# An expert network's four 64x64 products move behind layer 1's tail, and one bias moves ahead of a copy

## The chip, the cores and the metric

The kernel runs on one core of a Trainium2 chip. The metric is the device time of one execution in microseconds (us).

## What is computed

A small vision tower with one block over 512 tokens (8 images of 64 patches) of width 192: patch embedding (768 inputs), attention with rotary positions and 12 heads, and a feed-forward part of 32 experts, of which each token goes to its best two. An expert has four layers, in float32:

```python
h = gelu(jnp.einsum('nd,edh->enh', xt, W1) + b1[:, None, :])      # 192 -> 512
h = gelu(jnp.einsum('enh,ehg->eng', h, W2) + b2[:, None, :])      # 512 -> 512
z = jnp.einsum('eng,egb->enb', h, W3) + b3[:, None, :]            # 512 -> 64
out_all = jnp.einsum('enb,ebo->eno', z, Wl) + bl[:, None, :]      # 64 -> 192
sel = jnp.take_along_axis(out_all.transpose(1, 0, 2), topk_idx[:, :, None], axis=1)
y = (sel * topk_w[:, :, None]).sum(axis=1)
```

## The kernel before

Up to about 65 us the kernel embeds, attends, normalizes and chooses experts. GpSimd scatters the normalized tokens into slots in HBM, 64 slots per expert. The rest, which is what the change touches, works on *units*: a unit is a pair of experts with 64 slots each, so that 128 partitions are full. There are 16 units and, at place 12 (XAT), one unit "alone": half a pair, for an expert that got more tokens than it has slots. That makes 17 places (PLACES). Each unit goes through these stages:

- rows_t (L1223, L1224): TensorE transposes the unit's rows; DVE copies them (rows_in, L801 to L805).
- layer_1: eight records of 128x64 products (L1292), then the tail of 64x64 products (L1297), for the 64 of 192 input channels that are left over. ACT copies the result (L564).
- hidden_t (L1307): four transposes; DVE adds the bias and writes to SBUF (add_bias, L810); ACT applies the GELU (L581). The same again for layer 2, whose GELU is L585.
- layer_2 (L1322): eight products of 512 columns, four k-parts for each of two experts. Each product stands in the trace as two records. ACT copies the result (L577).
- layer_3 (L1340): products with 64 columns into bank 5. DVE adds its bias and puts the result on the diagonal of zbd (bottle, L884).
- layer_4 (L1356): four 64x64 products from zbd, into banks 5 and 7. DVE copies them out in four pieces (results, L893), SP stores them to HBM (L315).

The order is written out by hand as a pipeline over steps k: TensorE does layer 2 of unit k, layer 4 of k-2, the first transposes of k+1, layer 1 of k+2, the second transposes of k, rows of k+3, layer 3 of k-1. DVE does the results of k-2, the first bias of k+1, the second of k, the rows of k+3 and the evacuation of layer 3 of k-1. Steps 2 to 9 run in hardware loops. In steps 10 to 12 DVE first builds one-hot matrices (L944, L947), which TensorE transposes at the end of the step (turn_hot) into bank 7, for adding up the results of the last units at the end (combine, L1409). In steps 15 and 16 (`early`) layer 4 is done within layer 2, behind its first k-part.

Layer 3 writes a part of bank 5 of which another part holds layer 4's output. So it waits until the results of the step are copied:

```python
pe.wait_ge(g2_done, u + 1)
if not (isinstance(u, int) and u == 0):
    pe.wait_ge(o_done, u)
```

A ring of four places holds the experts' weights. In step k SP waits for the results of unit k-2 (o_done), stores them, loads layer 3's weights of k+2 and layer 2's of k+4 (L257), waits for layer 1 of unit k+2, and loads the rows and layer 1's weights of k+6. The results of units 0 to 13 go to HBM; the last of them is stored in step 15. Then GpSimd gathers every token's results with eight indirect DMAs (L461), and DVE adds them up, weighted (add_picked, L979).

Of the kernel before, what the change touches and what calls it, by code (L numbers as in the profile page):

```python
# [67 lines left out]
def vit_layer(nc, xp_d, wt_d, proj_d, rows_d, consts_d, experts_d, biases_d, bl_d, out_d):  # L68
# [3 lines left out]
    with ctx:  # L72
# [10 lines left out]
        def const(i):  # L83
# [96 lines left out]
        pre1, pre2, hb1, hb2, h1T_, h2Ta = (  # L180
            xp[:].rearrange("p t k -> p (t k)")[:, i * HID:(i + 1) * HID] for i in range(6))
# [6 lines left out]
        bank = [ctx.enter_context(nc.psum_tensor(f"bank{i}", [P, 512], F32)) for i in range(8)]  # L188
# [50 lines left out]
        def unit_at(g, k):  # L239

            return g * RING + k, k % RING, g + k // RING
# [6 lines left out]
        LOOP_END = 2 + TURNS * RING  # L248
# [410 lines left out]
        def _(dve):  # L659
# [148 lines left out]
            def add_bias(u, pair, k, out, bank_, ready, done):  # L808
                dve.wait_ge(ready, u + 1)
                dve.tensor_tensor(out[:].rearrange("p (k s) -> p k s", s=CAP),  # L810
                                  bank_[:].rearrange("p (k s) -> p k s", s=CAP),
                                  pair_bias(pair, k).to_broadcast([P, 2 * HT, CAP]), ALU.add).then_inc(done, 1)

            def pair_bias(pair, k):
                return b12[:, bass.ds(pair, 1), k, :].rearrange("p u k -> p (u k)").unsqueeze(2)
# [52 lines left out]
            def add_bias_alone(u, at, k, out, bank_, ready, done):  # L868
                dve.wait_ge(ready, u + 1)
                own = biases[:, bass.ds(at + 2 * HT * k, 2 * HT)].rearrange("p (n j e) -> p j n e", n=2, e=2)[:, :, :, 0]  # L870
                dve.tensor_tensor(out[:, 0:NH].rearrange("p (j n s) -> p j n s", j=2, s=CAP),
                                  bank_[:, 0:NH].rearrange("p (j n s) -> p j n s", j=2, s=CAP),
                                  own.unsqueeze(3).to_broadcast([P, 2, 2, CAP]), ALU.add).then_inc(done, 1)

            def bottle_alone(u, at):
                dve.wait_ge(l3_ps, u + 1)
                dve.tensor_scalar(zbd[64:P, 64:P], bank[5][64:P, 0:CAP], b3_up[64:P, bass.ds(at, 1)], None, ALU.add)\
                    .then_inc(z_done, 1)
# [8 lines left out]
            def results(u, s, sent):  # L887
                dve.wait_ge(o_ps, u + 1)
                dve.wait_ge(s_ob[s], sent)
                for e in range(2):  # L890
                    q = slice(64 * e, 64 * e + 64)
                    for c in range(2):
                        last = dve.tensor_copy(ob[q, s, c * (D // 2):(c + 1) * (D // 2)],  # L893
                                               OUT_BY[e][64 * c:64 * c + 64, :])
                last.then_inc(o_done, 1)

            def results_alone(u, s, sent):
                dve.wait_ge(o_ps, u + 1)
                dve.wait_ge(s_ob[s], sent)
                dve.tensor_copy(ob[64:P, s, :], OUT[64:P, :]).then_inc(o_done, 1)  # L900

            def step(g, k, first=0, total=None, own=None):

                def has(ahead):
                    return total is None or first <= k + ahead < total

                def whose(ahead):
                    if not isinstance(g, int) or k + ahead < XAT:
                        return g * RING + k + ahead
                    return k + ahead - 1  # L910

                def alone(ahead):
                    return own is not None and k + ahead == XAT
                u = g * RING + k
                if has(-2):
                    _, s, turn = unit_at(g, k - 2)
                    results_alone(u - 2, s, turn * 16 + 1) if alone(-2) else results(u - 2, s, turn * 16 + 1)
                if total is not None and k == PLACES - 1:
                    add_picked(0)
                if alone(1):  # L920
                    add_bias_alone(u + 1, own[0], 0, hb1, bank[3], ta_ps, a1_done)
                elif has(1):
                    add_bias(u + 1, whose(1), 0, hb1, bank[3], ta_ps, a1_done)
                if alone(0):
                    add_bias_alone(u, own[0], 1, hb2, bank[4], tb_ps, a2_done)
                elif has(0):
                    add_bias(u, whose(0), 1, hb2, bank[4], tb_ps, a2_done)
                if has(3):
                    rows_in(u + 3, (k + 3) % 2)
                if alone(-1):  # L930
                    bottle_alone(u - 1, own[1])
                elif has(-1):
                    bottle(u - 1, whose(-1))
# [77 lines left out]
            with dve.Fori(0, TURNS) as g:  # L1011
                for k in range(2, 2 + RING):
                    step(g, k)
            dve.wait_ge(xlist_done, 1)
            own = (dve.value_load(x_b12[:, 0:1], min_val=0, max_val=4 * HT * (UNITS - 1) + 1),
                   dve.value_load(x_b3[:, 0:1], min_val=0, max_val=2 * UNITS - 1))
# [8 lines left out]
            with dve.If(extra > 1):  # L1025
# [3 lines left out]
                with dve.Fori(1, extra) as j:  # L1029
                    at_b12 = dve.value_load(x_b12[:, bass.ds(j, 1)], min_val=0, max_val=4 * HT * (UNITS - 1) + 1)  # L1030
                    at_b3 = dve.value_load(x_b3[:, bass.ds(j, 1)], min_val=0, max_val=2 * UNITS - 1)
                    u = j + UNITS
# [12 lines left out]
        def _(pe):  # L1045
# [237 lines left out]
            def layer_1(u, s, b, arrived):  # L1283
                if is_alone(u):
                    layer_1_alone(u, s, b, arrived, 1)
                    return
                pe.wait_ge(x_done, u + 1)
                pe.wait_ge(s_lo[s], arrived)
                pe.wait_ge(crossed_done, u + 1)
                for n in range(2):  # L1290
                    for e in range(2):
                        mm(HALF_1[n][64 * e:64 * e + 64, :], xm[:, b, 64 - 64 * e:P - 64 * e],  # L1292
                           w1(s, e)[:, n * NH:n * NH + NH], start=True, stop=False, skip_group_check=True)
                for e, n in ((0, 0), (1, 1), (1, 0), (0, 1)):
                    q = slice(64 * n, 64 * n + 64)
                    weights = ring[q, s, TAIL + n * NH:TAIL + n * NH + NH] if e == n else crossed[q, b, :]
                    last = mm(HALF_1[n][64 * e:64 * e + 64, :], xt[q, b, 64 * e:64 * e + 64], weights,  # L1297
                              start=False, stop=True, skip_group_check=True)
                last.then_inc(l1_ps, 1)
# [44 lines left out]
            def layer_4(u, s, bank_7_free=0):  # L1344
                if is_alone(u):
                    layer_4_alone(u, s, 1)
                    return
                if isinstance(u, int):
                    pe.wait_ge(z_done, u + 1)
                if bank_7_free:  # L1350
                    pe.wait_ge(hot_read, bank_7_free)
                for e in range(2):
                    q = slice(64 * e, 64 * e + 64)
                    for c in range(2):
                        w = WC - D + c * (D // 2)
                        last = mm(OUT_BY[e][64 * c:64 * c + 64, :], zbd[q, q], ring[q, s, w:w + D // 2], start=True, stop=True)  # L1356
                last.then_inc(o_ps, 1)

            def step(g, k, total=None):

                def has(ahead):
                    return total is None or 0 <= k + ahead < total

                def at(ahead):

                    u, s, turn = unit_at(g, k + ahead)
                    return u, s, turn * 16 + 16

                early = total is not None and k in (PLACES - 2, PLACES - 1)
                if has(0) and not (isinstance(g, int) and g + k == 0):  # L1370
                    layer_2(*at(0), within=(*at(-2)[:2], 0) if early else None, bottled=at(-2)[0] if has(-2) else None)
                if has(-2) and not early:
                    layer_4(*at(-2)[:2], k - LOOP_END if total is not None and k > LOOP_END else 0)
                if total is not None and k == PLACES - 1:
                    combine(0, 0)
                if has(1):
                    hidden_t(at(1)[0], pre1, bank[3], c1_done, ta_ps)
                if has(2):
                    u, s, arrived = at(2)
                    layer_1(u, s, s % 2, arrived)  # L1380
                if has(0):
                    hidden_t(at(0)[0], pre2, bank[4], c2_done, tb_ps)
                if has(3):
                    rows_t(*at(3))
                if has(-1):
                    u, s, arrived = at(-1)
                    layer_3(u, s, s % 2, arrived)
# [47 lines left out]
            u, s, turn = unit_at(0, PLACES - 1)  # L1435
# [9 lines left out]
            with pe.If(extra > 1):  # L1445
                with pe.Fori(1, extra) as j:
                    u = j + UNITS
# [75 lines left out]
```

## Time and profile before

| | |
|---|---|
| median of 3 runs | 235.32 us (234.65 to 236.71) |
| profiled execution | 234.37 us, of which the span of the trace is 232.5 us |
| TensorE busy (products) | 197.3 us, 85% |
| VectorE (DVE) busy | 130.3 us, 56% |
| ScalarE (ACT) busy | 85.9 us, 37% |
| read from HBM | 59.97 MB |

The profiled execution is one execution; its own time is 1.87 us longer than the span of its instructions. Times in the rows are microseconds from the span's start, and "L1322" is line 1322 of the kernel. PE is TensorE, PEld its weight loads, SPq the DMA issues of SyncE. A row `[2.46 <-PE bank L1356]` says that the engine stood still for 2.46 us ahead of it, until line 1356 was done. A matmul's end in the trace is modelled. Some matmul records are missing.

### The profile page before, as it was taken

The numbers are of one execution on the slowest core, as the hardware profiler recorded it, in microseconds if no ns is written. First come the engines' busy times: TensorE is split into PE (matmuls) and PEld (weight loads), VectorE is DVE, ScalarE is ACT, GpSimd is POOL, SyncE is SP. The second block draws the span as 40 slices with busy tenths as digits, with TensorE's granted clock in tenths as the row PEclk, the third lists the DMA queues.
The fourth block names the chain that finished last, engine by engine and source line by source line (L and its number), as shares of the span: only waits on it lengthen the run. The fifth ranks groups of instructions, "written<-read, shape, count | busy, mean of one in ns | idle before, by whom it ended". The sixth has DMA issues, their size and how long they took to land.

```text
span 232.5 us, 4389 instructions
## 1 busy us (share of the span) xinstructions
PE 197.3 (85%) x1562; PEld 122.3 (53%) x1564; DVE 130.3 (56%) x441; ACT 85.9 (37%) x215; POOL 49.3 (21%) x75
## 2 busy tenths in 40 slices
PE   7689979968959956099999999999999999999182
PEld 7567546746823422075566556655655645545062
DVE  0247996687378333054546544654798946654253
ACT  2124776545350330043354435443454254431000
POOL 8134110137600777600000000000000000027300
PEclk9999999995697995569999999999999999999859
DMA  5999999991151793196999999999999995202102
GB/s 182 308 443 419 388 408 410 436 348 62 68 157 67 243 384 121 54 358 222 421 426 401 416 428 423 329 388 405 430 413 399 434 417 228 79 25 62 40 0 70
DMA packets 19441, 65.75 MB, mean 283 GB/s; under 512 B 2339, under 2 KB 11617, under 8 KB 17246
## 3 DMA queue, kind: packets, MB, share of 16 engines
q1 hardware_dynamic: 17886, 63.32, 70.2%
q0 software_dynamic: 1536, 2.19, 3.2%
q8 instruction: 11, 0.18, 0.3%
q14 instruction: 8, 0.07, 0.1%
HBM read 59.97 MB, written 6.49 MB: 286 GB/s over the span
## 4 chain that ended last, share of the span: by engine, by line
PE 68%; another core or an unknown queue 10%; DVE 9%; issue 4%; DMA 4%; SPq 1%; ACT 1%; POOL 1%; DVEq 0%; POOLq 0%
PE bank L1322 24%; PE bank L1307 8%; PE bank L1340 6%; PE bank L1292 6%; PE bank L1297 4%; DMA xp<-in_xp 4%; PE bank L1356 2%; PE bank L1058 2%; PE bank L1409 2%; PE bank L1189 2%; PE bank L1191 1%; DVE xp L810 1%; PE bank L1077 1%; DVE wt L893 1%
## 5 line engine op out<-in xcount | busy, mean ns | idle before, releaser
L1322 PE MATMUL bank<-ring,xp 128*64 128x512 f32 x256 | 63.3, 617 | 1.4 <-ACT xp L581 1.4
L810 DVE TENSOR_TENSOR xp<-bank,biases 128x512 f32<-128x512 f32 x32 | 22.0, 691 | 32.5 <-PE bank L1307 17.0
L1322 PEld LDWEIGHTS bank<-ring,xp 128*64 128x64 f32 x256 | 27.5, 142 | 22.3 <-issue 12.8
L461 POOL DMA_INDIRECT qk_area<-results_d,sl x8 | 8.0, 999 | 111.8 <-issue 111.8
L893 DVE COPY wt<-bank 64x96 f32<-64x96 f32 x64 | 16.3, 255 | 26.3 <-PE bank L1356 25.5
L1307 PE MATMUL bank<-cst,xp 128*128 128x128 f32 x128 | 21.4, 291 | 7.8 <-ACT xp L577 6.5
L577 ACT ACTIVATE xp<-bank 128x512 f32<-128x512 f32 x16 | 9.6, 598 | 45.6 <-PE bank L1322 30.0
L1307 PEld LDWEIGHTS bank<-cst,xp 128*128 128x128 f32 x128 | 13.7, 142 | 18.2 <-ACT xp L577 8.0
L1292 PE MATMUL bank<-ring,wt 128*64 128x256 f32 x128 | 18.2, 407 | 3.8 <-issue 2.5
L581 ACT ACTIVATE xp<-xp 128x512 f32<-128x512 f32 x16 | 10.1, 631 | 23.8 <-DVE xp L810 23.8
L564 ACT ACTIVATE xp<-bank 128x256 f32<-128x256 f32 x32 | 10.3, 374 | 11.9 <-PE bank L1297 8.9
L1297 PE MATMUL bank<-crossed,xt 64*64 64x256 f32 x64 | 12.0, 415 | 1.6 <-issue 1.6
L1292 PEld LDWEIGHTS bank<-ring,wt 128*64 128x64 f32 x128 | 8.2, 141 | 9.6 <-issue 5.6
L884 DVE TENSOR_SCALAR zbd<-bank,biases 64x64 f32<-64x64 f32 x32 | 9.1, 283 | 7.3 <-remote 4.3
L1356 PEld LDWEIGHTS bank<-ring,zbd 64*64 64x64 f32 x128 | 3.5, 140 | 16.6 <-issue 9.7
L1058 PE MATMUL bank<-wt,xp 128*128 128x192 f32 x48 | 8.9, 335 | 3.3 <-DMA xp<-in_xp 2.9
L1356 PE MATMUL bank<-ring,zbd 64*64 64x96 f32 x128 | 6.7, 283 | 4.9 <-DVE zbd L884 4.9
L1297 PE MATMUL bank<-ring,xt 64*64 64x256 f32 x64 | 10.9, 418 | 0.0
L443 POOL DMA_INDIRECT slots_d<-xn,spill_sl x8 | 7.8, 973 | 13.8 <-DVE spill_sl L863 11.7
L1340 PE MATMUL bank<-xp,ring 128*64 128x64 f32 x128 | 9.0, 251 | 1.5 <-DVE wt L893 1.5
L1058 PEld LDWEIGHTS bank<-wt,xp 128*128 128x128 f32 x48 | 7.7, 190 | 4.3 <-DMA xp<-in_xp 3.5
L1340 PEld LDWEIGHTS bank<-xp,ring 128*64 128x64 f32 x128 | 7.8, 158 | 3.1 <-issue 3.1
(224 smaller groups left out, 342.7 us busy)
## 6 DMA issues: line engine op xcount, KB each, us to landing
ring<-in_experts SPq DMA_DIRECT2D x16, 2048.0 KB, 11.5
ring<-in_experts SPq DMA_DIRECT2D x16, 768.0 KB, 10.7
ring<-in_experts SPq DMA_DIRECT2D x16, 352.0 KB, 7.2
slots_d<-blank SPq DMA_DIRECT2D x2, 1536.0 KB, 22.9
xp<-in_xp SPq DMA_DIRECT2D x4, 384.0 KB, 7.5
kx<-slots_d SPq DMA_DIRECT2D x16, 96.0 KB, 8.8
results_d<-wt SPq DMA_DIRECT2D x14, 96.0 KB, 6.1
ring<-in_experts SPq DMA_DIRECT2D x1, 1024.0 KB
```

The source lines that it names most:

```text
L564: last = act.activation(pre1[:, n * NH:n * NH + NH], HALF_1[n], ACT.Copy)
L577: act.activation(pre2[:], bank[2][:], ACT.Copy).then_inc(c2_done, 1)
L581: act.activation(h1T_, hb1[:], ACT.Gelu).then_inc(g1_done, 1)
L810: dve.tensor_tensor(out[:].rearrange("p (k s) -> p k s", s=CAP), bank_[:].rearrange("p (k s) -> p k s", s=CAP), pair_bias(pair, k).to_broa ...
L893: last = dve.tensor_copy(ob[q, s, c * (D // 2):(c + 1) * (D // 2)], OUT_BY[e][64 * c:64 * c + 64, :])
L1058: last = mm(bank[t % 2][:, 0:D], xp[:, t, k * P:(k + 1) * P], wt[:, k, :], start=k == 0, stop=k == KT - 1)
L1292: mm(HALF_1[n][64 * e:64 * e + 64, :], xm[:, b, 64 - 64 * e:P - 64 * e], w1(s, e)[:, n * NH:n * NH + NH], start=True, stop=False, skip_gro ...
L1297: last = mm(HALF_1[n][64 * e:64 * e + 64, :], xt[q, b, 64 * e:64 * e + 64], weights, start=False, stop=True, skip_group_check=True)
L1307: last = tr(out_bank[:, k * P:(k + 1) * P], pre[:, k * P:(k + 1) * P], ident)
L1322: last = mm(bank[2][q, :], h1T[:, k, q], ring[:, s, c:c + HID], start=k == 0, stop=k == HT - 1)
L1340: last = mm(bank[5][q, 0:CAP], ring[:, s, c:c + BOT], h2T[b][:, k, q], start=k == 0, stop=k == HT - 1)
L1356: last = mm(OUT_BY[e][64 * c:64 * c + 64, :], zbd[q, q], ring[q, s, w:w + D // 2], start=True, stop=True)
```

## The change

On TensorE, layer 4 of a step (but not the early one of steps 15 and 16) is called behind layer 1 instead of behind layer 2. On DVE, adding the first bias comes ahead of copying layer 4's results, in every step. No instruction is added or removed.

```diff
--- before.py
+++ after.py
@@ -912,15 +912,15 @@
                 def alone(ahead):
                     return own is not None and k + ahead == XAT
                 u = g * RING + k
+                if alone(1):
+                    add_bias_alone(u + 1, own[0], 0, hb1, bank[3], ta_ps, a1_done)
+                elif has(1):
+                    add_bias(u + 1, whose(1), 0, hb1, bank[3], ta_ps, a1_done)
                 if has(-2):
                     _, s, turn = unit_at(g, k - 2)
                     results_alone(u - 2, s, turn * 16 + 1) if alone(-2) else results(u - 2, s, turn * 16 + 1)
                 if total is not None and k == PLACES - 1:
                     add_picked(0)
-                if alone(1):
-                    add_bias_alone(u + 1, own[0], 0, hb1, bank[3], ta_ps, a1_done)
-                elif has(1):
-                    add_bias(u + 1, whose(1), 0, hb1, bank[3], ta_ps, a1_done)
                 if alone(0):
                     add_bias_alone(u, own[0], 1, hb2, bank[4], tb_ps, a2_done)
                 elif has(0):
@@ -1369,8 +1369,6 @@
                 early = total is not None and k in (PLACES - 2, PLACES - 1)
                 if has(0) and not (isinstance(g, int) and g + k == 0):
                     layer_2(*at(0), within=(*at(-2)[:2], 0) if early else None, bottled=at(-2)[0] if has(-2) else None)
-                if has(-2) and not early:
-                    layer_4(*at(-2)[:2], k - LOOP_END if total is not None and k > LOOP_END else 0)
                 if total is not None and k == PLACES - 1:
                     combine(0, 0)
                 if has(1):
@@ -1378,6 +1376,8 @@
                 if has(2):
                     u, s, arrived = at(2)
                     layer_1(u, s, s % 2, arrived)
+                if has(-2) and not early:
+                    layer_4(*at(-2)[:2], k - LOOP_END if total is not None and k > LOOP_END else 0)
                 if has(0):
                     hidden_t(at(0)[0], pre2, bank[4], c2_done, tb_ps)
                 if has(3):
```

## Rows read from the trace of the kernel before

**Rows 1.** The page: busy tenths in 40 slices of 5.8 us.
```profile
PE   7689979968959956099999999999999999999182
...
PEclk9999999995697995569999999999999999999859
DMA  5999999991151793196999999999999995202102
```

**Rows 2.** The chain of waits, step 8: start us, us, what.
```profile
152.22 0.33 PE bank L1356 x8
...
154.74 0.59 PE bank L1307 x4
```

**Rows 3.** Timeline, step 8: start us, us, engine line op [idle before <-releaser].
```profile
152.15 0.40 PE L1356 MATMUL bank<-ring,zbd 64*64 64x96 f32 x8
...
152.48 0.66 PE L1307 MATMUL bank<-cst,xp 128*128 128x128 f32 x4
152.62 1.06 DVE L893 COPY wt<-bank 64x96 f32<-64x96 f32 x4 [2.46 <-PE bank L1356]
...
153.70 0.33 SPq L315 DMA_DIRECT2D results_d<-wt  x1
153.71 0.69 DVE L810 TENSOR_TENSOR xp<-bank,biases 128x512 f32<-128x512 f32 x1
...
154.08 0.14 PEld L1297 LDWEIGHTS bank<-ring,xt 64*64 64x64 f32 x2 [0.38 <-issue]
...
154.67 0.42 PEld L1307 LDWEIGHTS bank<-cst,xp 128*128 128x128 f32 x4 [0.39 <-issue]
...
155.47 0.79 PE L1340 MATMUL bank<-h2Tb,ring 128*64 128x64 f32 x13
...
161.36 0.33 SPq L315 DMA_DIRECT2D results_d<-wt  x1
```

**Rows 4.** Timeline, steps 10 and 12.
```profile
168.41 0.69 DVE L947 TENSOR_TENSOR kx<-kx 128x512 f32<-128x512 f32 x1
...
169.13 1.06 DVE L893 COPY wt<-bank 64x96 f32<-64x96 f32 x4
...
170.34 0.97 PE L1340 MATMUL bank<-h2Tb,ring 128*64 128x64 f32 x16
...
183.87 1.06 DVE L893 COPY wt<-bank 64x96 f32<-64x96 f32 x4
...
185.07 0.94 PE L1340 MATMUL bank<-h2Tb,ring 128*64 128x64 f32 x16
```

**Rows 5.** Timeline, step 14.
```profile
197.39 0.49 PE L1278 MATMUL bank<-ring,zbd 128*64 128x192 f32 x2
```

**Rows 6.** Timeline, step 15.
```profile
203.77 1.06 DVE L893 COPY wt<-bank 64x96 f32<-64x96 f32 x4
...
205.39 1.42 PE L1307 MATMUL bank<-cst,xp 128*128 128x128 f32 x8
...
206.09 1.46 DVE L810 TENSOR_TENSOR xp<-bank,biases 128x512 f32<-128x512 f32 x2 [1.26 <-PE bank L1307]
...
206.75 0.97 PE L1340 MATMUL bank<-xp,ring 128*64 128x64 f32 x16
...
207.49 1.00 POOL L461 DMA_INDIRECT qk_area<-results_d,sl  x1 [109.71 <-issue]
```

**Rows 7.** Timeline, tail.
```profile
216.61 1.00 POOL L461 DMA_INDIRECT qk_area<-results_d,sl  x1 [0.30 <-issue]
219.12 0.58 DVE L884 TENSOR_SCALAR zbd<-bank,biases 64x64 f32<-64x64 f32 x2 [4.31 <-remote]
...
220.63 1.06 DVE L893 COPY wt<-bank 64x96 f32<-64x96 f32 x4
...
221.84 1.57 PE L1340 MATMUL bank<-xp,ring 128*64 128x64 f32 x16 [1.49 <-DVE wt L893]
```

**Rows 8.** Loads of layer 2's weights: the view of that line.
```profile
DMA to landing us min/median/max: 7.6/11.5/20.5
```

## The prediction

> **What bounds the kernel now.** I read the page first. Counted from 0, slices 18 to 36 have TensorE busy nine tenths or more, at the full granted clock [rows 1]. The DMA engines look just as full, so the next question is which of the two sets the pace. The chain of waits answers it [rows 2]: between 152.22 and 155.33 us it consists of five TensorE pieces that touch each other (the first and the last are shown), layer 4, layer 1's transposes, layer 1 in two forms, layer 2's transposes, with no wait on a DMA. A step takes 161.36 - 153.70 = 7.66 us [rows 3], all of it TensorE. Weights land a median 11.5 us after issue, 20.5 us at the longest [rows 8]. Layer 2's weights are issued four steps ahead, that is some 30 us, so transfers have spare time here.
>
> The timeline of one step [rows 3] then shows what the change touches. Layer 4 of unit k-2 starts at 152.15. DVE copies its result out from 152.62 to 153.68, and SP stores it from 153.70. Layer 3 of unit k-1 starts at 155.47. In the code layer 3 waits for exactly those copies (o_done), because it writes the PSUM bank that they read. Now the copies end 1.79 us before layer 3 wants to start, so that wait costs nothing. This spare time is what the change spends.
>
> **The change part by part: a plain step.** TensorE's work stays the same, only its order moves.
>
> First, what is saved. Layer 4 leaves its place, where it held 0.33 us of the chain [rows 2], so layer 1's transposes start at 152.15 instead of 152.48. It comes back right behind layer 1's tail, which has the same 64x64 shape. In rows 3 the second transposes start at 154.67, and all between moves 0.33 earlier. Nothing in the listed rows gives the price of one change of shape alone, so I bound it: not below nothing, and not over layer 4's whole 0.33 us, since its 8 products must be paid. I take half, 0.15. The saving then moves the natural start of layer 3 from 155.47 to about 155.32.
>
> That a change of shape costs something is seen in the weight loads: they stay ahead of the products within a group, but stand idle 0.38 us before the first one of layer 1's 64x64 tail and 0.39 us before the transposes behind it [rows 3]. The Trainium skill, TensorEngine Tiling (Array Packing), section Key Properties, says that changing the tiling mode drains the engine. By that rule alone the move is a gain, because one change of mode per step goes.
>
> Second, what is added. With layer 4 gone, layer 1's tail ends 0.33 earlier, and layer 4 starts at about 154.67 - 0.33 - 0.10 = 154.24, where the 0.10 is an estimate of the gap ahead of the second transposes (0 to 0.15, part of the same half of 0.33). The time from layer 4's start to the copies' start is 152.62 - 152.15 = 0.47 us, and the copies take 1.06 [rows 3]. So they end at 154.24 + 0.47 + 1.06 = 155.77. Layer 3 follows the end of copies that it waits for by 221.84 - (220.63 + 1.06) = 0.15 us [rows 7]. It starts at 155.92 at the latest; without the drain layer 4 can be up to 0.07 shorter, which gives 155.85. Against 155.47 a step loses 0.38 to 0.45 us. I take 0.40; the bounds are 0.30 (a release within 0.05) and 0.55 (TensorE refills slowly after standing still). Nothing hides this: layer 2 of the next unit is queued behind the waiting layer 3 on TensorE, and ACT's copy of layer 2 behind that. Steps 2 to 9 are plain: 8 x 0.40 = 3.2 us.
>
> DVE's first bias now goes ahead of the copies. In a plain step that costs nothing: its transposes end near 152.8, it runs 0.69 us [rows 3] and is over by 153.7, before layer 4 has begun. That the first GELU gets its input some 0.8 us sooner brings nothing, since layer 2 needs it only after layer 3.
>
> Also at nothing: the copies' end moves by 155.77 - 153.68 = 2.1 us, so SP's store, the load of layer 3's weights (k+2), that of layer 2's (k+4), and behind them on the same queue the rows and layer 1's weights (k+6) go out about 2 us later. The cover is the 30 us minus at most 20.5 us of rows 8 for the largest, and the others have as many steps. If that cover were gone it would cost up to 2 us once, not per step. GpSimd has nothing queued that waits for this until the tail. DVE's second bias, row copies and evacuation of layer 3 move by about 0.4 us, as layer 3 does; of layer 2 only the last of its four k-parts needs that evacuation, and it comes over 2 us later still.
>
> **Steps 10 to 14** [rows 4]. In steps 10 to 12 DVE builds one-hot matrices ahead of its step. In step 10 the last of that ends at 168.41 + 0.69 = 169.10, and the copies follow at 169.13. Now 0.69 of bias goes between: copies 169.82 to 170.88, layer 3 at about 171.05 instead of 170.34, +0.72. Step 12 has the same pattern (copies at 183.87, at once behind the one-hot work; layer 3 at 185.07): 183.87 + 0.69 + 1.06 + 0.15 + 0.03 = 185.80, +0.73. In steps 11 and 13 layer 4's copies again start as soon as layer 4 is done: 0.40 each. In step 14 layer 4 is the single 128x64 product at 197.39 [rows 5], of the same shape as layer 2 before it and not as layer 1's tail; there the move adds a change of shape (+0.15), and its one short copy is in time. Sum: 0.72 + 0.40 + 0.73 + 0.40 + 0.15 = 2.4 us.
>
> **Step 15 and the tail** [rows 6, 7]. Here layer 4 already stands inside layer 2 and stays. But DVE's order changes too: the copies ran at 203.77 to 204.83, under layer 2, and the bias waits for transposes that start at 205.39 and runs from 206.09. Now the copies stand behind it: 206.81 to 207.87. Two things wait. Layer 3 at 206.75 moves to 207.87 + 0.15 = 208.02, +1.27. And the last store moves by 206.81 - 203.77 = 3.04, with GpSimd's eight gathers, which start at 207.49 when that store has landed, one every 1.3 us to 216.61 + 1.00. The tail hangs on them: TensorE and DVE stand still until 219.12, 1.5 us after the last gather's instruction, though layer 3's records end long before. If the tail keeps its form it moves by 3.04. TensorE gets about 1.8 us more room ahead of that hold and may do one item more in it, worth up to 0.9. So 2.1 to 3.04, I take 2.6, bounds 1.3 (only layer 3's delay counts) and 3.6.
>
> Sum: 3.2 + 2.4 + 2.6 = 8.2 us. The profiled execution took 234.37 us for its span of 232.5, so it becomes 242.6; the median of the runs shown is 0.95 above it, and I predict 243.5.
>
> **The rivals.**
> (a) The wait does not bite. If the copies end before 155.32, layer 3 starts on time and only the saved change of shape is left, in 12 steps -0.15 x 12 = -1.8 us, with the tail's +2.6: 236.1, no slower than before within 1%. It decides at 155.77 - 155.32 = 0.45 us: so much shorter would layer 4's end, the release or the 1.06 us of copies have to be. For it: TensorE's records are modelled at their ends. Against: the copies' start and end are DVE's own rows. The skill's rule on tiling above speaks for this side.
> (b) The hold in the tail goes. If TensorE's stand until 219.12 does not return when the gathers come later, 4 to 5 us of it are gained, and layer 3's work is done before: 3.2 + 2.4 + 1.3 - 4.5 = +2.4, 237.7. For it: nothing in the code makes TensorE wait for the gathers. Against: it ends at 219.12, 1.5 us after the last gather's instruction [rows 7], about when that gather's data can have landed.
> (c) The granted clock falls. It stood at 0.5 to 0.6 of full, the lower of its two levels, in slices 15 to 17, around a slice in which TensorE had nothing to do [rows 1]. One step of 7.66 us at 1.2 instead of 2.4 GHz costs up to 7.7 us more: 251 and above. Against: slices 5 and 8, with TensorE busy 7 and 6 tenths, kept full clock, and a step with 0.4 us of idle time is 95% busy.
>
> **Chances.** Forecast 0.80, (a) 0.07, (b) 0.09, (c) 0.04. The forecast's own bounds are 10 x 0.30 + 2 x 0.6 + 0 + 1.3 = 5.5 and 10 x 0.55 + 2 x 0.85 + 0.3 + 3.6 = 11.1, or 240.8 to 246.4; downward I reach 1.8 further toward (b). The range is 239.0 to 246.8. A measurement of this kernel tells a change from none at about 1%. Faster by more than that takes (a) and (b) together: 0.03. Within 1%: 0.07. Slower: 0.90.
>
> **What the profile would show.** In a plain step layer 4 right behind layer 1's tail; the copies ending about 0.45 us after the point at which layer 3 could start; layer 3 idle before, released by the copies' line; a step of 8.06 us. In step 15 the store about 3 us later relative to layer 2's end. I would be wrong if TensorE shows no idle time ahead of layer 3, or if the gathers' shift does not reach the end.

## The result and the profile after

| | before | after |
|---|---|---|
| median of 10 runs each, same chip | 234.49 us (231.64 to 236.71) | 240.07 us (237.42 to 242.38) |
| profiled execution | 234.37 us, span 232.5 us | 240.80 us, span 239.0 us |
| TensorE busy (products) | 197.3 us | 197.2 us |

The ratio after to before is 1.0245 (95% interval 1.0176 to 1.0314): the change costs some 5.7 us. Some executions are disturbed and take some per cent longer: the ratios here and below leave them out, the medians do not, and the profiles of experiments 2, 3, 4 and 7 are of such executions, so that their totals can't be set against the others. TensorE does the same work; the time came as standing still. The two strings of the page stand beside [rows 1]: eights and sevens where nines stood in the second half, and a clock that stays at full there.

```profile
PE   8589978968769962299999999999989899979273
...
PEclk9999999995688987579999999999999999999957
```

To put the difference in its place I cut both spans at the ends of layer 2's last records for units 2, 10 and 15.

| stretch | before | after | difference |
|---|---|---|---|
| start to layer 2 of unit 2 | 106.2 | 107.3 | +1.1 |
| steps 2 to 9 (8 steps) | 61.37 | 64.63 | +3.26 |
| steps 10 to 14 | 37.93 | 39.98 | +2.05 |
| from layer 2 of unit 15 to the end | 27.07 | 27.08 | 0.0 |

(Spans stand rounded to 0.1 us in the text.)

The first stretch isn't touched by the change. It took from 104.3 to 110.3 us in the profiles of this study, in kernels that have it alike, so one profile's total can't be compared more finely than that; the other stretches can. The steps lost 5.3 us, nearly the whole difference of the medians, and the tail nothing.

The steps didn't all lose alike. Cut at the end of each unit's layer 2, steps 2 to 9 lost 0.45, 0.35, 0.35, 0.61, 0.45, 0.35, 0.35 and 0.35 us. The hardware loop runs twice over four steps, and the three that lost more are the first step of each turn and the seam between the turns. The other five are the plain step, from 7.66 to 8.00 us.

The timeline of the step that answers to [rows 3] (start, us, engine, line, tiles, in brackets the idle time before and its releaser):

```profile
155.84 0.66 PE L1307 MATMUL bank<-cst,xp 128*128 128x128 f32 x4
...
156.64 0.69 DVE L810 TENSOR_TENSOR xp<-bank,biases 128x512 f32<-128x512 f32 x1 [2.88 <-PE bank L1307]
...
157.92 0.35 PE L1356 MATMUL bank<-ring,zbd 64*64 64x96 f32 x8
...
158.19 0.66 PE L1307 MATMUL bank<-cst,xp 128*128 128x128 f32 x4
158.33 1.06 DVE L893 COPY wt<-bank 64x96 f32<-64x96 f32 x4 [1.00 <-PE bank L1356]
...
159.41 0.33 SPq L315 DMA_DIRECT2D results_d<-wt  x1
...
159.53 0.76 PE L1340 MATMUL bank<-h2Tb,ring 128*64 128x64 f32 x13 [0.47 <-DVE wt L893]
...
163.84 0.66 PE L1307 MATMUL bank<-cst,xp 128*128 128x128 f32 x4
```

Read it from the bottom. The step takes 163.84 - 155.84 = 8.00 us instead of 7.66. Layer 3 (L1340) carries a wait that it didn't have, on DVE's copies (L893). They end at 158.33 + 1.06 = 159.39, layer 3 starts 0.14 later. They start 0.41 us after layer 4, which now stands behind layer 1's tail. In [rows 3] the second transposes start 0.80 us ahead of layer 3; here 158.19 + 0.80 = 158.99, so layer 3 is 0.54 us late. The first bias (L810) is over at 157.33, before layer 4 starts: DVE's order costs nothing here.

The chain of waits says the same (start, us, what). Where [rows 2] had only TensorE, DVE's copies are now a link of it, four with short pauses; the first and the last are shown.

```profile
158.10 0.21 PE bank L1356 x6
158.31 0.02 issue
158.33 0.25 DVE wt L893
...
159.13 0.27 DVE wt L893
159.40 0.14 issue
159.53 0.48 PE bank L1340 x5
```

And the view of all waits counts it (us in total, times, longest). Of it 5.9 us are eleven waits ahead of step 15, 1.15 us are in step 15 and 3.4 us in the tail. In the trace of before this pair of lines had 1.5 us, once, in the tail.

```profile
PE bank L1340 <- DVE wt L893: 10.5, 13, 3.4
```

Step 10, which answers to [rows 4]: the bias slips in between the one-hot work (L947) and the copies, and layer 3 waits 0.69 us.

```profile
172.79 0.69 DVE L947 TENSOR_TENSOR kx<-kx 128x512 f32<-128x512 f32 x1
...
173.52 0.69 DVE L810 TENSOR_TENSOR xp<-bank,biases 128x512 f32<-128x512 f32 x1
...
174.13 1.05 DVE L893 COPY wt<-bank 64x96 f32<-64x96 f32 x4
...
175.32 0.94 PE L1340 MATMUL bank<-h2Tb,ring 128*64 128x64 f32 x16 [0.69 <-DVE wt L893]
```

Step 15, which answers to [rows 6]. Layer 2 of unit 15 ends at 211.89. The store (L315) starts 2.38 us behind that; before, it started 0.60 us ahead of it. Layer 3 waits 1.15 us.

```profile
211.82 1.42 PE L1307 MATMUL bank<-cst,xp 128*128 128x128 f32 x8
...
213.19 1.05 DVE L893 COPY wt<-bank 64x96 f32<-64x96 f32 x4
...
214.27 0.33 SPq L315 DMA_DIRECT2D results_d<-wt  x1
...
214.38 0.76 PE L1340 MATMUL bank<-xp,ring 128*64 128x64 f32 x13 [1.15 <-DVE wt L893]
```

The tail, which answers to [rows 7]:

```profile
222.25 0.87 DVE L979 SCALAR_TENSOR_TENSOR prob<-qk_area,w,prob 128x192 f32<-128x192 f32 x2 [4.62 <-DMA qk_area<-results_d,sl]
...
223.78 0.57 DVE L884 TENSOR_SCALAR zbd<-bank,biases 64x64 f32<-64x64 f32 x2
...
227.01 1.06 DVE L893 COPY wt<-bank 64x96 f32<-64x96 f32 x4 [0.66 <-remote]
227.53 1.00 POOL L461 DMA_INDIRECT qk_area<-results_d,sl  x1 [0.30 <-issue]
228.22 1.57 PE L1340 MATMUL bank<-xp,ring 128*64 128x64 f32 x16 [3.42 <-DVE wt L893]
```

Counted from the end of layer 2 of unit 15 (205.46 before, 211.89 after), the last gather starts at +15.6 instead of +11.2, the copies of unit 15 (L893) at +15.1 instead of +15.2, and the last layer 3 at +16.3 instead of +16.4. So the gathers moved by 4.4 us (the store by 3.0, and it took longer to land), and what follows TensorE's hold didn't move. DVE stood still 4.31 us ahead of L884 [rows 7]; now it stands still 4.62 us ahead of L979, for the gathers' data, and finds L884's input ready when that is over. The hold now shows behind layer 4: its records end at 224.80, and the copies of its result start at 227.01. Experiments 9 and 12 come back to it.

### The profile page after: what moved, and what is told of

Its sections match the earlier page's. It is cut to its first block, busy times and chain, and to the rows that moved or that the text cites. A ratio compares the mean times of both kernels' runs of the same rounds, so it can differ in the third digit from the quotient of the medians.

```text
span 239.0 us, 4391 instructions
## 1 busy us (share of the span) xinstructions
PE 197.2 (83%) x1562; PEld 124.6 (52%) x1564; DVE 130.2 (54%) x441; ACT 87.1 (36%) x215; POOL 49.5 (21%) x75
## 4 chain that ended last, share of the span: by engine, by line
PE 55%; DVE 17%; issue 8%; another core or an unknown queue 8%; DMA 6%; SPq 1%; POOL 1%; ACT 1%; DVEq 1%; POOLq 0%
PE bank L1322 20%; PE bank L1292 5%; DVE wt L893 5%; PE bank L1340 5%; DMA xp<-in_xp 4%; PE bank L1307 4%; PE bank L1297 3%; DVE xp L810 2%; PE bank L1409 2%; PE bank L1058 2%; DVE kx L944 2%; PE bank L1189 2%; DMA qk_area<-results_d,sl 1%; PE bank L1191 1%
## 5 line engine op out<-in xcount | busy, mean ns | idle before, releaser
L810 DVE TENSOR_TENSOR xp<-bank,biases 128x512 f32<-128x512 f32 x32 | 22.1, 691 | 50.2 <-PE bank L1307 34.1
L1322 PEld LDWEIGHTS bank<-ring,xp 128*64 128x64 f32 x256 | 27.8, 142 | 22.5 <-issue 12.9
L1307 PEld LDWEIGHTS bank<-cst,xp 128*128 128x128 f32 x128 | 13.7, 143 | 24.4 <-issue 11.6
L893 DVE COPY wt<-bank 64x96 f32<-64x96 f32 x64 | 16.3, 254 | 13.1 <-PE bank L1356 11.8
L564 ACT ACTIVATE xp<-bank 128x256 f32<-128x256 f32 x32 | 10.5, 380 | 15.1 <-PE bank L1297 11.2
L581 ACT ACTIVATE xp<-xp 128x512 f32<-128x512 f32 x16 | 10.1, 630 | 14.4 <-DVE xp L810 14.4
L1340 PE MATMUL bank<-xp,ring 128*64 128x64 f32 x128 | 8.8, 250 | 6.9 <-DVE wt L893 6.9
L1340 PEld LDWEIGHTS bank<-xp,ring 128*64 128x64 f32 x128 | 7.8, 158 | 8.7 <-issue 8.7
L1297 PE MATMUL bank<-ring,xt 64*64 64x256 f32 x64 | 10.9, 418 | 0.0
L884 DVE TENSOR_SCALAR zbd<-bank,biases 64x64 f32<-64x64 f32 x32 | 9.0, 283 | 3.3 <-PE bank L1340 2.7
L1340 PE MATMUL bank<-h2Tb,ring 128*64 128x64 f32 x128 | 7.5, 227 | 3.6 <-DVE wt L893 3.6
L585 ACT ACTIVATE xp<-xp 128x512 f32<-128x512 f32 x8 | 5.0, 630 | 12.5 <-DVE xp L810 8.5
```

The source lines that it names most:

```text
L564: last = act.activation(pre1[:, n * NH:n * NH + NH], HALF_1[n], ACT.Copy)
L581: act.activation(h1T_, hb1[:], ACT.Gelu).then_inc(g1_done, 1)
L884: last = dve.tensor_scalar(zbd[q, q], bank[5][q, 0:CAP], b3[q, bass.ds(pair, 1)], None, ALU.add)
L1307: last = tr(out_bank[:, k * P:(k + 1) * P], pre[:, k * P:(k + 1) * P], ident)
L1322: last = mm(bank[2][q, :], h1T[:, k, q], ring[:, s, c:c + HID], start=k == 0, stop=k == HT - 1)
L1340: last = mm(bank[5][q, 0:CAP], ring[:, s, c:c + BOT], h2T[b][:, k, q], start=k == 0, stop=k == HT - 1)
```

## Experiments

Times in the text are medians, each against the kernel before on the same chip. The medians of before in the runs beside them were 234.47 us (1 to 4), 232.78 us (5 to 8), 236.06 us (9 and 10) and 233.50 us (11 and 12). Stretches are those of the table above.

**1. TensorE's half of the change alone.** As the second hunk of the change: layer 4 behind layer 1, DVE's order as before.

> TensorE's order as in the change, DVE's as before. If layer 3's wait for the copied results is what costs, the copies still end where they do in the changed kernel, and now the first bias (0.69 us) and GELU (0.63 us) come behind them: layer 2 of the next unit, which started 0.7 us behind the copies, has to wait about 0.75 us more in each step, 8.7 to 8.8 us a step against 8.00. The tail is that of before. In all 7 to 9 us slower than the changed kernel, 246 to 249 us. If the order on DVE does not matter (rival), it stays at the changed kernel's 240.

Measured: 245.65 us, ratio 1.0374 (1.0275 to 1.0472). Steps 2 to 9 took 69.50 us (8.67 a plain step), steps 10 to 14 41.32, the tail 26.42. The steps alone are 11.5 us over before, 4.9%, and the medians differ by 4.8%; the ratio is the lowest of the three figures.

```profile
160.44 1.06 DVE L893 COPY wt<-bank 64x96 f32<-64x96 f32 x4 [4.64 <-PE bank L1356]
...
161.53 1.29 DVE L810 TENSOR_TENSOR xp<-bank,biases 128x512 f32<-128x512 f32 x2
161.65 0.94 PE L1340 MATMUL bank<-h2Tb,ring 128*64 128x64 f32 x16 [0.47 <-DVE wt L893]
...
162.26 0.63 ACT L581 ACTIVATE xp<-xp 128x512 f32<-128x512 f32 x1 [3.61 <-DVE xp L810]
...
163.03 1.51 PE L1322 MATMUL bank<-ring,xp 128*64 128x512 f32 x6 [0.45 <-ACT xp L581]
```

Layer 3's wait is the same 0.47 us. A second one comes behind it: the first bias stands behind the copies, its GELU (L581) behind that, and layer 2 waits for the GELU. So the two halves of the change don't add up: with the reordering on TensorE in place, the one on DVE takes away about half of what it costs in the steps, 11.5 us against 5.3 in the changed kernel.

**2. DVE's half alone.** As the first hunk of the change: the bias ahead of the copies, layer 4 as before.

> DVE's order as in the change, TensorE's as before. Plain steps keep 7.66 us, since the copies end near 155.0 of step 8 and layer 3 starts at 155.5. Steps 10 and 12 lose 0.7 us each, step 15 loses 1.2 us and the last store moves 3.0 us later. With the tail's net of 0 to 2.6 us that is 1.4 to 4.0 us over before. Rival: the whole loss of the change comes from DVE's order, 5.5 us over before.

Measured: 235.78 us, ratio 1.0049 (0.9993 to 1.0105). Steps 2 to 9 took 61.26 us, 10 to 14 39.11 (+1.2: step 10 +0.56, step 12 +0.61), the tail 28.05 (+1.0). In a plain step the copies end at 155.57 and layer 3 starts at 156.11 without a wait:

```profile
154.52 1.05 DVE L893 COPY wt<-bank 64x96 f32<-64x96 f32 x4
...
156.11 0.56 PE L1340 MATMUL bank<-h2Tb,ring 128*64 128x64 f32 x7
```

**3. DVE's order changed in step 15 alone.** This isolates the term that I had priced at 2.6 us.

```diff
+                bias_first = total is not None and k == PLACES - 2
+                if bias_first:
+                    first_bias()
                 if has(-2):
...
+                if not bias_first:
+                    first_bias()
```

> The kernel before, with DVE's new order in step 15 alone. The store of unit 13 is 3.0 us later relative to layer 2 of unit 15, and layer 3 of unit 14 1.2 us later. If the predicted tail holds (the gathers are what the end hangs on), it is 2.1 to 3.0 us slower than before; if the tail gives the delay back, as the changed kernel's profile suggests, 0 to 1 us. Rival: the tail is the main loss, 4 us or more.

Measured: 233.82 us, ratio 1.0020 (0.9973 to 1.0067). The store came 2.38 us behind layer 2 of unit 15, as in the changed kernel, and the tail took 28.4 us. By the ratio the term is worth 0.5 us, with -0.6 to 1.6 allowed; 2.6 is out.

**4. The change without its part in step 15.** The same edit with `bias_first = not (total is not None and k == PLACES - 2)`, on the changed kernel.

> The changed kernel, with DVE's old order in step 15 alone. Plain steps stay at 8.00 us. The store of unit 13 comes 3 us earlier relative to layer 2 of unit 15. Faster than the changed kernel by as much as e3 is slower than before: 2.1 to 3.0 us by the predicted tail, 0 to 1 us if the tail gives the delay back.

Measured: 238.73 us, ratio 1.0197 (1.0115 to 1.0278), against 1.0245 for the whole change. Steps 64.62 and 39.99 us as in the changed kernel, the store back at -0.61 us from the end of layer 2 of unit 15, the tail 27.26. The loss is there without the part in step 15: the steps' 5.3 us are 2.3% and lie inside the interval. Whether step 15 adds anything these two intervals, which overlap, don't tell. With the new order in step 15 the tails of this study were 27.1, 28.1, 28.4, 27.2 and 26.9 us, with the old one 27.1, 26.4, 27.3, 27.0, 27.3 and 26.8 (kernels with their gathers where they were): means 27.5 and 27.0. Without the profiles of experiments 2, 3, 4 and 7 the means are 27.2 and 26.9.

**5. The change, with layer 3's result in another bank.** In the loops and up to unit 14 layer 3 writes a free part of bank 1, and waits for what reads that bank, not for the copies. Outside the loops layer 1, which shares the bank, waits for DVE to have evacuated layer 3's result (not shown).

```diff
+        def z3(u, extra=False):
+            in_1 = u <= PLACES - 3 if isinstance(u, int) else not extra
+            return bank[1][:, NH:NH + CAP] if in_1 else bank[5][:, 0:CAP]
...
-                if not (isinstance(u, int) and u == 0):
+                if isinstance(u, int) and u > PLACES - 3:
                     pe.wait_ge(o_done, u)
+                else:
+                    pe.wait_ge(c1_done, min(u + 4, PLACES) if isinstance(u, int) else u + 4)
```

> The changed kernel, with layer 3's output in the free half of bank 1 (for units 0 to 14), so that it waits for ACT's copy of layer 1 and no longer for DVE's copies of layer 4. If that wait is the whole cost and the saved change of shape is real, layer 3 starts 0.54 us earlier and a plain step falls from 8.00 us to 7.46, 0.2 below before's 7.66; with steps 10, 12 and 15 that is 8 us less than the changed kernel, 231 to 233 us, 1% faster than before. Rival 1: layer 4 behind layer 1's tail costs time by itself; the step stays at 7.7 or above. Rival 2: the price is the later loads on SP's queue, and the step stays near 8.0.

Measured: 235.91 us, ratio 1.0161 (1.0101 to 1.0220). I expected a gain and got a loss. In a plain step the wait is gone and the step takes 7.49 us; layer 3 starts while the copies still run:

```profile
160.38 1.06 DVE L897 COPY wt<-bank 64x96 f32<-64x96 f32 x4 [1.00 <-PE bank L1367]
...
161.05 0.79 PE L1351 MATMUL bank<-xp,ring 128*64 128x64 f32 x13
```

Steps 2 to 9 gained 1.4 us (59.95). Steps 10 to 14 lost 2.2 (40.14), since bank 1 brought waits of its own, on ACT's copies of layer 1 (1.6 and 1.1 us, once each), which there stand behind a late GELU. That leaves 2 to 3 us of the measured loss that this profile doesn't show; its execution, 234.65 us, was the second lowest of six. This part stays open.

**6. The same other bank in the kernel before.**

> Control for e5: the kernel before with the same move of layer 3's output. Nothing is gained, since layer 3 did not wait there; ACT's copy of layer 1 ends at 155.61 of step 8, 0.14 us behind layer 3's start at 155.47, so a step gets 0.1 to 0.3 us longer, 1 to 4 us in all. Rival: bank 5 was in some way slow by itself, and it gets faster than before.

Measured: 244.11 us, ratio 1.0533 (1.0470 to 1.0596), far beyond what I expected. Steps 63.82 and 44.03 us. Here the bias comes late on DVE, the GELU after it, and ACT's copy of layer 1 (L568 and, for the single expert, L595) behind both:

```profile
163.53 0.63 ACT L585 ACTIVATE xp<-xp 128x512 f32<-128x512 f32 x1 [1.58 <-DVE xp L814]
164.07 0.64 ACT L568 ACTIVATE xp<-bank 128x256 f32<-128x256 f32 x2
...
164.85 0.76 PE L1351 MATMUL bank<-xp,ring 128*64 128x64 f32 x13 [0.21 <-ACT xp L568]
...
174.07 1.06 PE L1351 MATMUL bank<-h2Tb,ring 128*64 128x64 f32 x16 [1.97 <-ACT xp L595]
```

Experiments 5 and 6 took one wait away and put in another. Their totals can't price the first one; the next can.

**7. The change, with layer 3 waiting for the half of the copies that concerns it.** Of the four pieces two lie in bank 5, where layer 3 writes, and two in bank 7. A semaphore for each pair.

```diff
-                last.then_inc(o_done, 1)
+                    last.then_inc(o5_done if e == 0 else o_done, 1)
...
-                if not (isinstance(u, int) and u == 0):
-                    pe.wait_ge(o_done, u)
+                if isinstance(u, int) and u > XAT:
+                    pe.wait_ge(o_done, u) if u == XAT + 1 else pe.wait_ge(o5_done, u - 1)
+                elif not (isinstance(u, int) and u == 0):
+                    pe.wait_ge(o5_done, u)
```

> The changed kernel, with a semaphore of its own after the first two of the four copies, those that read bank 5; layer 3 waits for that one. The release comes 0.53 us sooner against a wait of 0.54, so in plain steps the stall is gone or below 0.05 us: 7.46 to 7.5 us a step. In steps 10, 12 and 15 0.35, 0.35 and 0.7 us of waiting stay. In all 232 to 234 us. Rival: the loss is not the wait for the copies, and the step stays at 8.0.

Measured: 233.73 us, ratio 1.0033 (0.9987 to 1.0079). The orders on TensorE and on DVE are those of the changed kernel; only the wait is shorter, and what is left of the 2.45% can't be told from nothing.

```profile
156.34 0.34 PE L1359 MATMUL bank<-ring,zbd 64*64 64x96 f32 x8
...
156.75 1.08 DVE L894 COPY wt<-bank 64x96 f32<-64x96 f32 x4 [1.00 <-PE bank L1359]
...
157.42 0.39 PE L1343 MATMUL bank<-h2Tb,ring 128*64 128x64 f32 x3
```

Layer 3 starts 157.42 - 156.61 = 0.81 us behind the second transposes (L1308 here, at 156.61), its natural place, with no wait, before the copies end at 157.83. SP's store, and the loads of weights queued behind it, still wait for all four copies, so the later loads aren't what the change costs. The plain step takes 7.49 us: 0.51 less than 8.00, and 0.17 less than the 7.66 of before. The first number is the price of the wait, the second what the move saves. Steps 2 to 9 took 60.24 us, 1.1 under before. Steps 10 to 14 took 38.63, still 0.7 over before (0.25 in step 10, 0.47 in steps 11 and 12, -0.17 in step 13, 0.15 in step 14), the tail 26.85.

**8. Experiment 5 with DVE's old order in step 15.**

> e5 with DVE's old order in step 15 alone: the last store 3 us sooner. If the tail gives that back anyway, the same as e5 within 1 us; by the predicted tail 2 to 3 us faster than e5.

Measured: 237.22 us, ratio 1.0216 (1.0161 to 1.0271). Steps 60.19 and 40.14 us, the store at -0.61, the tail 27.33 against 27.23. Moving the store back 3 us gained nothing here either; the medians went the other way by 1.3 us, with intervals that overlap.

**9. The kernel before without the gathers.** GpSimd writes one element in place of each pair of indirect DMAs, so DVE doesn't wait for data. The results of units 0 to 13 are left out of the output; DVE's adding is still done, on whatever the buffer holds.

```diff
             for t in range(TILES):
-                for k in range(2):
-                    pool.indirect_dma_start(picked[:, t, k, :], None, results_d,
...
+                done(pool.memset(scratch[:], 0.0), s_pick[t])
```

> The kernel before without GpSimd's eight gathers at the end: each is replaced by a small memset, and the results of units 0 to 13 are left out of the output (zeros are added). In the tail of before TensorE signals layer 3 of unit 15 13.6 us behind layer 2 of unit 15, though its records end at 8.5. If the gathers hold it, the signal comes at 8.5 to 9 and the tail shrinks by about 5 us, 229 to 230 us. If it is something else (rival: fetching of instructions, the clock), the signal stays at 13 to 14 and the time falls by under 1 us.

Measured: 229.65 us, ratio 0.9769 (0.9631 to 0.9906). The tail took 21.01 us instead of 27.07.

```profile
212.33 0.97 PE L1336 MATMUL bank<-h2Tb,ring 128*64 128x64 f32 x16
213.33 0.58 DVE L880 TENSOR_SCALAR zbd<-bank,biases 64x64 f32<-64x64 f32 x2
214.07 0.40 PE L1352 MATMUL bank<-ring,zbd 64*64 64x96 f32 x8
214.85 1.06 DVE L889 COPY wt<-bank 64x96 f32<-64x96 f32 x4
216.06 0.94 PE L1336 MATMUL bank<-xp,ring 128*64 128x64 f32 x16 [1.59 <-DVE wt L889]
```

DVE's L880 (L884 elsewhere) follows layer 3's records at once. In the kernel before, the same layer 3 has its records at 213.00 to 213.97, but DVE starts on them at 219.12 [rows 7], 5.15 us later, released by what the row calls "remote". The semaphore events in the trace tell which side is late: TensorE's signal for this layer 3 is recorded at 219.09, 5.12 us behind the records' end, and DVE starts 0.03 behind the signal. With the gathers gone, the signal comes 0.02 us behind the records. So what the gathers hold is TensorE or its signal, not DVE.

**10. The same, with DVE's order of step 15 changed.** It leaves out what 9 does.

> e9 with DVE's new order in step 15. Without gathers the late store costs nothing, and what stays is layer 3 of unit 14 starting 1.2 us later. If the tail of before gave delays back only because TensorE is held there by the gathers, this is 1.2 us slower than e9. If the tail has other slack, it is the same as e9.

Measured: 227.30 us, ratio 0.9643 (0.9516 to 0.9769). The tail took 21.91 us, 0.90 more than in 9, about layer 3's own delay of 1.10 that this trace shows on TensorE. In these two profiles the delay does reach the end once the hold is gone. The medians of four runs each lie the other way, by 2.35 us, with intervals that overlap, so they don't bear it out.

**11. The change only where it gains.** Experiment 7, with layer 4 behind layer 1 and the bias ahead only in the loops and in steps 11 and 13.

```diff
+                bias_first = total is None or k in (11, 13)
...
+                behind_1 = total is None or k in (11, 13)
```

> The changed order, with the early semaphore of e7, only where it paid there: steps 2 to 9, 11 and 13; before's order on both engines in steps 10, 12, 14 and 15. Steps of 7.49 us against 7.66 in 8 steps and 0.16 us in each of two more give 1.3 + 0.3 = 1.6 us less than before, 0.7%, with before's tail. If that is right it is the fastest of all; rival: steps at the borders between the two orders lose what the others gain, and it equals before.

Measured: 234.09 us against 233.50, ratio 0.9963 (0.9917 to 1.0009). Steps 60.11 and 38.15 us, the tail 26.84: 1.3 us under the stretches of before. The measurement doesn't tell it from no change.

**12. The kernel before with the gathers later.** One wait more on GpSimd: the gathers start after the copies of unit 14.

```diff
+            pool.wait_ge(o_done, PLACES - 2)
             for t in range(TILES):
```

> The kernel before, with one more wait on GpSimd: its eight gathers start only when the results of unit 14 are copied, 5.2 us behind layer 2 of unit 15 instead of 2.0; nothing else moves. By my prediction the tail hangs on the gathers and the end moves by 3.0 us. If the tail has slack in another form, 0 to 1 us.

Measured: 232.70 us, ratio 0.9935 (0.9892 to 0.9978), the fastest kernel of the study that computes the whole. The tail took 25.62 us, 1.45 less, though the gathers start 3.5 us later.

```profile
209.12 1.01 POOL L462 DMA_INDIRECT qk_area<-results_d,sl  x1 [110.38 <-DVE wt L894]
...
213.02 0.87 DVE L980 SCALAR_TENSOR_TENSOR prob<-qk_area,w,prob 128x192 f32<-128x192 f32 x2 [4.77 <-DMA qk_area<-results_d,sl]
...
214.53 0.57 DVE L885 TENSOR_SCALAR zbd<-bank,biases 64x64 f32<-64x64 f32 x2
215.16 0.40 PE L1357 MATMUL bank<-ring,zbd 64*64 64x96 f32 x8 [2.21 <-DVE zbd L885]
...
217.08 1.06 DVE L894 COPY wt<-bank 64x96 f32<-64x96 f32 x4
218.26 1.00 POOL L462 DMA_INDIRECT qk_area<-results_d,sl  x1 [0.30 <-issue]
218.29 1.57 PE L1341 MATMUL bank<-xp,ring 128*64 128x64 f32 x16 [2.73 <-issue]
```

Layer 3 of unit 15 got through before the hold: DVE takes it over at 214.53, 10.9 us behind layer 2 of unit 15 (203.6) instead of 13.7, and the last layer 3 starts at +14.7 instead of +16.4. Later gathers don't make a later tail.

**The hold in all profiles.** The same semaphore events put the experiments side by side (us from the end of layer 2 of unit 15; "signal" is TensorE's, for the layer 3 and the layer 4 of unit 15).

| kernel | first gather | last gather | layer 3: records end, signal | layer 4: records end, signal | tail |
|---|---|---|---|---|---|
| before | 2.0 | 11.2 | 8.5, 13.6 | 14.9, 14.9 | 27.1 |
| experiments 4, 6, 8, 11 | 2.0 | 11.1 to 11.2 | 8.5, 13.4 to 13.5 | 14.7, 14.7 to 14.8 | 26.8 to 27.3 |
| the changed kernel | 6.4 | 15.6 | 9.6, 9.9 | 12.9, 15.0 | 27.1 |
| 2 and 3 | 5.0 | 14.2, 14.4 | 9.6, 10.7 and 12.1 | 11.8 and 13.2, 15.7 and 16.4 | 28.1, 28.4 |
| 12 | 5.5 | 14.7 | 8.5, 9.0 | 12.0, not recorded | 25.6 |
| 9, no gathers | | | 8.5, 8.5 | 9.7, 9.7 | 21.0 |

Where the gathers start at 2.0 us or earlier (before, experiments 1, 4, 6, 8 and 11), layer 3's signal comes 2.3 to 2.5 us behind the start of the last gather, in every one of the six. Where they start at 5.0 us or later (the changed kernel, experiments 2, 3, 5, 7 and 12), it comes 0.3 to 0.6 us behind its own records in the changed kernel, 5 and 12, and 0.2 to 2.5 us in 2, 3 and 7, always ahead of the last gather. In the changed kernel it is then layer 4 whose signal is late, by 2.1 us (in 2 and 3 by 3.9 and 3.2).

## Why the prediction came out as it did

The median, 240.07 us, lies in the range of 239.0 to 246.8, 3.4 us under the forecast, on the side forecast. Of the 3.4, 0.8 is the median of before (234.49 here, 235.32 there), 0.3 the steps, and the other 2.3 is put down to the tail. The mechanism in the steps was right, their sum in part by luck. One term, the tail's, was wrong.

- **The wait of layer 3 in a plain step: right.** Forecast: copies end at 155.77 and layer 3 starts at 155.92 at the latest for transposes at 152.15, 3.70 to 3.77 us on. Measured: 159.53 - 155.84 = 3.69. The plain step is 8.00 us against 8.06: it lost 0.35 us where I took 0.40, which for eight steps would be 2.8 us. The 3.26 us measured meet the 3.2 of the sum only because three steps at the loop's turns lost 0.45 to 0.61, which I hadn't thought of; no run here tells why they did. Experiment 7 shows that it is this wait: shortened, it takes the loss with it. That disposes of rival (a), whose time went by a wait that doesn't bite.
- **The saved change of shape: taken as 0.15 us of 0 to 0.33, measured 0.17** (7.66 to 7.49 in experiments 5 and 7). It hides behind the wait, as long as the wait is there, and it is a third of the 0.51 us that the wait costs. What is measured is the move of layer 4 behind products of its own shape; that the change of shape is what it saves is argued, no run isolates it. The Trainium skill, TensorEngine Tiling (Array Packing), section Key Properties, says that a change of tiling mode drains the engine; the two experiments agree with it in sign.
- **DVE's order in plain steps: right**, nothing (experiment 2). What I didn't weigh is that without it TensorE's move alone would have cost 3.7% or more (experiment 1).
- **Steps 10 to 14: 2.4 forecast, 2.05 measured.** Step by step 0.57, 0.35, 0.63, 0.34 and 0.15, for 0.72, 0.40, 0.73, 0.40 and 0.15. I let the bias's full 0.69 us pass on, without taking off the saved shape change, which these steps have too.
- **Step 15: right as far as DVE and TensorE go.** The store moved by 2.98 us (3.04 forecast), layer 3 by 1.20 (1.27), and 1.1 of it passed on to layer 2 of unit 16.
- **The tail: the step that failed.** "The tail hangs on them [...] If the tail keeps its form it moves by 3.04. [...] I take 2.6, bounds 1.3 and 3.6." Measured: 0.0 us in the pair of profiles and 0.5 by the ratio of experiment 3 (-0.6 to 1.6); between experiment 4 and the changed kernel, and between 8 and 5, the medians differ by 1.3 us in opposite directions. So the gathers' shift didn't reach the end, which I had named as a sign of being wrong. The reading of [rows 7], that what DVE and TensorE stand still for ends with the last gather, holds for the kernel before: there, and in five more kernels with gathers as early, layer 3's signal follows the last gather's start by 2.3 to 2.5 us. The step that failed is to let that tie move along with the gathers ("if the tail keeps its form"). It didn't keep its form: when the gathers came 4.4 us later, layer 3's signal came at 9.9 instead of 13.6 us behind layer 2 of unit 15, DVE waited for the gathers' data meanwhile, and the hold fell on layer 4, whose signal came at 15.0, against 14.9 before. I had allowed for one item more ahead of the hold, worth up to 0.9 us; it took up the whole shift. That the two tails agree to 0.01 us is no rule: different layers are held in them, and nothing here shows that the one hold must end where the other did. Rival (b) had later gathers free layer 3, with -4.5 us for it. That much came true, and the gain didn't: the profiled time, 240.8 us, lies between the forecast's 242.6 and the 236.8 that (b) comes to.
- **The clock (c): no fall.** The granted clock was 1.00 from 107 to 211 us, which is steps 2 to 14, with a wait of about half a microsecond in each plain step.

Had I set the tail at 0.5, the sum would have been 3.2 + 2.4 + 0.5 = 6.1 us, against 5.7 measured.

Open: how the gathers hold TensorE. The records of its products look normal and their signals come late. One pair of figures speaks for the signals alone being late: in the kernel before, layer 3's signal and that of the 0.92 us of products behind it (L1409) come 0.06 us apart, at 219.09 and 219.15, where they are 0.85 us apart without gathers. That is an argument, no run shows it. What decides on which layer the hold falls, and for how long, is open as well. The 2 to 3 us of experiment 5 and the dearer steps at the loop's turns are open too. Experiments 11 and 12 weren't tried together.

## What to carry to other kernels

When a producer moves nearer to its consumer, count the whole way between them (the products, the start of the copies, the copies, the release) against the time that other work leaves, and ask first whether the consumer's wait covers more than it touches: here half the copies lay in another bank, and waiting for the right half took the loss away. Ask also whether a wait that you read in the trace stays where it is when its neighbours move. A delay that arrives at an engine which stands still anyway must be priced against that standing still, from both sides, before it is put into the sum. A move that touches two engines is two changes: measured alone, one cost 3.7% and the other 0.5%, which can't be told from nothing, and both together 2.45%. And check a sum step by step: here a term that came out right in total was too high in five steps and too low in three.

## What the runs showed of the hardware

- Indirect DMAs of GpSimd held back TensorE's signals: in the kernel before, layer 3's records end at 213.97, its signal is recorded at 219.09 and its reader runs at 219.12. In six kernels the signal came 2.3 to 2.5 us behind the start of the last of eight such DMAs. Without them (experiment 9) the reader follows within 0.1 us and the tail is 6.06 us shorter. Started 3.5 us later (experiment 12) they cost 1.45 us less.
- Layer 4 moved behind products of its own shape, one change of shape less in a step, was worth 0.17 us (experiments 5 and 7).
- DVE's copies began 0.41 us after the first of eight 64x64 products, and TensorE 0.14 us after DVE's last copy ended (the changed kernel).
